# Deform neighbours by predicated copies, and two lower corners weighed on ScalarE: a four-layer convolution kernel

**Profiler page.** How to read it: one execution, slowest core, us unless ns; L and a number is a source line. 1 busy time by engine, 2 the same in 40 slices (tenths; PEclk the granted TensorE clock), 3 DMA queues, 4 the chain that set the end, 5 groups by cost and what they waited for, 6 DMA issues and landing times. The chain is left out here.

```text
span 10287.3 us, 87165 instructions
## 1 busy us (share of the span) xinstructions
PE 5564.9 (54%) x26226; PEld 3412.3 (33%) x26226; DVE 6521.4 (63%) x7085; ACT 2084.8 (20%) x3544; POOL 6285.6 (61%) x5206
## 2 busy tenths in 40 slices
PE   4544766577765546577765546577765632222121
PEld 3322224355532224355532224355522211111111
DVE  5799556699955446699955456699955433333333
ACT  1333222233302212233302212223302200000000
POOL 0000017677766547677766647677767557777777
PEclk7877787688876777788877777788877765555555
DMA  2000123322233423322233423322233323333333
GB/s 66 19 0 0 52 88 96 103 78 78 78 105 106 114 95 96 103 78 78 77 103 108 120 92 96 104 79 76 77 105 116 107 86 97 97 97 97 98 97 89
DMA packets 443196, 887.47 MB, mean 86 GB/s; under 512 B 119072, under 2 KB 268918, under 8 KB 439924
## 3 DMA queue, kind: packets, MB, share of 16 engines
q0 software_dynamic: 248832, 679.81, 22.4%
q1 hardware_dynamic: 190708, 129.65, 4.3%
q10 hardware_dynamic: 3456, 75.50, 1.8%
HBM read 763.04 MB, written 121.53 MB: 86 GB/s over the span
## 5 line engine op out<-in xcount | busy, mean ns | idle before, releaser
L633 POOL DMA_INDIRECT gathered_corners<-gather_table,metas x5184 | 6277.3, 1211 | 3978.3 <-issue 2926.9
L692 DVE TENSOR_TENSOR gathered_corners<-gathered_corners,metas 128x2304 f32<-128x2304 f32 x432 | 1105.2, 2558 | 1733.6 <-DMA gathered_corners<-gather_table,metas 1673.5
L1270 PE MATMUL ps<-ident,sampled 128*128 128x128 f32 (+1 forms) x2160 | 500.7, 384 | 2518.0 <-DVE sampled L697 2447.3
L1073 ACT COPY sampled_by_channel<-ps 128x512 f32<-128x512 f32 x576 | 336.7, 585 | 4581.1 <-PE ps L1270 3164.2
L1270 PEld LDWEIGHTS ps<-ident,sampled 128*128 128x128 f32 (+1 forms) x2160 | 332.9, 186 | 2747.6 <-issue 2482.9
L1341 PE MATMUL ps<-region,woff 128*128 (+1 forms) x3456 | 1182.1, 498 | 23.6 <-ACT region L1058 23.6
L1267 PE MATMUL ps<-ident,weighted_corners 128*128 128x128 f32 (+1 forms) x5760 | 855.6, 317 | 249.4 <-DVE weighted_corners L690 247.2
L1267 PEld LDWEIGHTS ps<-ident,weighted_corners 128*128 128x128 f32 (+1 forms) x5760 | 811.0, 219 | 334.7 <-issue 206.0
L861 DVE TENSOR_TENSOR work<-work 128x768 f32<-128x768 f32 x960 | 889.2, 954 | 17.7 <-ACT work L1136 11.1
L1341 PEld LDWEIGHTS ps<-region,woff 128*128 128x128 f32 x3456 | 654.6, 192 | 499.5 <-issue 49.2
L1254 PE MATMUL ps<-sampled_by_channel,w 128*64 128x256 f32 x2880 | 714.2, 467 | 28.3 <-ACT sampled_by_channel L1074 21.5
(11 more groups left out here) (205 smaller groups left out, 6909.4 us busy)
## 6 DMA issues: line engine op xcount, KB each, us to landing
gathered_corners<-gather_table,metas POOLq DMA_INDIRECT x5184
x_after_layer<-region ACTq DMA_DIRECT2D x8, 4608.0 KB, 12.7
gather_table<-tabst SPq DMA_DIRECT2D x192, 192.0 KB
region<-in_x_dram ACTq DMA_DIRECT2D x12, 1536.0 KB
region<-x_after_layer ACTq DMA_DIRECT2D x4, 4608.0 KB, 16.2
res<-x_after_layer SPq DMA_DIRECT2D x144, 128.0 KB
out_dram<-ob SPq DMA_DIRECT2D x144, 128.0 KB
indices_and_weights<-region SPq DMA_DIRECT2D x16, 810.0 KB, 4.9
```

The lines of the kernel that those rows point to most:

```text
L633: pool.indirect_dma_start(out=G[:, s % NG, k, :], out_offset=None, in_=table, in_offset=bass.IndirectOffsetOnAxis(ap=idx[:, s * KK + k:s * ...
L692: ch.own(ch.after().tensor_tensor(Gs, Gs, w.unsqueeze(2).to_broadcast([128, 4 * KK, C]), ALU.mult))
L1270: mm = pe.transpose(out_m, V[:, s % 2, 128 * m:min(128 * m + 128, KK * C)], ident[:, :])
```

**Starting point.**

| what | value |
|---|---|
| time, median of 3 runs (lowest to highest) | 10290.74 us (10277.66 to 10291.46) |
| time of the profiled execution; its span | 10289.03 us; 10287.3 us |
| busy: PE, DVE, ACT, POOL | 5564.9, 6521.4, 2084.8, 6285.6 us |
| last 1850 us (8420 to 10270): POOL, DVE, ACT busy | 1458.83, 678.42, 104.28 us |
| there, DVE L692 waiting for the gather's DMA | 902.6 us, 130 times |
| pass 0, deform tiles (415 to 1000): DVE, ACT, POOL busy of 585 us | 545.59, 185.23, 0 us |
| pass 3, deform tiles (6650 to 7460): DVE, PE, POOL busy of 810 us | 744.44, 606.62, 640.46 us |
| starts of the same sampling step (L690) in two tiles of pass 3 | 7056.73 and 7121.99 us |
| DVE idle before L861 for ScalarE's weights (L1136) in a tile of pass 0 | 0.92 us |
| the gather's instruction (L633): count, shortest, median, longest | 5184; 940, 946, 3309 ns |

**Computes.**

```python
# layer 1: every channel is sampled at its own shifted place, one value for each point
cy = jnp.clip(coords[..., 0], 0.0, h - 1); cx = jnp.clip(coords[..., 1], 0.0, w - 1)
y0, y1, x0, x1 = floor(cy), ceil(cy), floor(cx), ceil(cx)
v_t = dy * (v_rt - v_lt) + v_lt
v_b = dy * (v_rb - v_lb) + v_lb
out = dx * (v_b - v_t) + v_t
# layer 3: nine taps of four corners each, the corners shared by all channels
val = g00 * (1 - wy1) * (1 - wx1) + g01 * (1 - wy1) * wx1 + g10 * wy1 * (1 - wx1) + g11 * wy1 * wx1
out = einsum('bckhw,ock->bohw', val * mask[:, None], weight)
```

**Patch.** In a deform tile ScalarE no longer makes four weights; it makes a mask from the sign of the offset, two weights, and for each source row two default neighbours (negated differences). VectorE overwrites the defaults with the right-hand differences where the mask is set (`copy_predicated`, twice for each source row), multiplies both by their weights and adds. The weighing and the accumulation of a source row are issued during the next row. In the final stage VectorE multiplies only corners 0 and 1 of the nine taps; ScalarE multiplies corners 2 and 3 in 18 activations of 128 x 64, scaled by a copy of the weights, and VectorE waits for them before it adds.

```diff
@@ -228,9 +231,10 @@
         eq = T[:, 3 * CHUNK:5 * CHUNK]
         eqT = T[:, 5 * CHUNK:7 * CHUNK]
         u_, v_ = T[:, 0:DN], T[:, DN:2 * DN]
-        cx = T[:, 2 * DN:6 * DN].rearrange("p (b n) -> p b n", b=4)
+        near_w, far_w, right = (T[:, q * DN:(q + 1) * DN] for q in range(2, 5))
         hy = T[:, 6 * DN:8 * DN].rearrange("p (b n) -> p b n", b=2)
-        inner, prod, prod2, prod3 = (T[:, q * DN:(q + 1) * DN] for q in range(8, 12))
+        near = [T[:, q * DN:(q + 1) * DN] for q in (8, 9)]
+        far = [T[:, q * DN:(q + 1) * DN] for q in (10, 11)]
         steps_x = T[:, 12 * DN:].rearrange("p (h w) -> p h w", w=STEP_W)
         omT = T[:, 0:TILES * 54].rearrange("p (t j) -> p t j", j=54)
         cst_n, cst_0 = (2 * ROWS + 2) * PAD2, TILES * 54
...
@@ -689,7 +693,13 @@
                         w4 = w.rearrange("p (k q) -> p q k", q=4).unsqueeze(3).to_broadcast([128, 4, KK, C])
                         ins = ch.after().tensor_tensor(W[:].rearrange("p q (k c) -> p q k c", c=C), Gq, w4, ALU.mult)
                     else:
-                        ch.own(ch.after().tensor_tensor(Gs, Gs, w.unsqueeze(2).to_broadcast([128, 4 * KK, C]), ALU.mult))
+                        if prepare:
+                            ch.own(ch.after().tensor_tensor(Gs, Gs, w.unsqueeze(2).to_broadcast([128, 4 * KK, C]), ALU.mult))
+                        else:
+                            upper = G[:, b].rearrange("p k (q c) -> p k q c", c=C)[:, :, 0:2, :]
+                            w2 = w.rearrange("p (k q) -> p k q", q=4)[:, :, 0:2].unsqueeze(3).to_broadcast([128, KK, 2, C])
+                            ch.own(ch.after().tensor_tensor(upper, upper, w2, ALU.mult))
+                            v.wait_ge(lower_weighed, g * STEPS + (s + 1))
                         G2 = G[:, b]
                         ch.own(ch.after().tensor_tensor(G2[:, :, 0:2 * C], G2[:, :, 0:2 * C], G2[:, :, 2 * C:4 * C], ALU.add))
 
...
@@ -847,62 +857,58 @@
                                  clipped, t + 1)
 
                         around = pad2_1[:, bass.ds(y0, DROWS + 2 * R), :]
-                        ch.own(v.tensor_tensor(steps_x, around[:, :, 1:], around[:, :, :PAD2 - 1], ALU.subtract))
+                        ch.named(v.tensor_tensor(steps_x, around[:, :, 1:], around[:, :, :PAD2 - 1], ALU.subtract), steps_made, t + 1)
                         ch.named(ch.after().tensor_reduce(mx, T[:, 0:2 * DN], AX.X, ALU.max, apply_absolute_value=True), u_max, t + 1)
                         place(0)
                         v.wait_ge(max_tr, t + 1)
                         ch.own(ch.after().tensor_reduce(mxrow, ps[0:1, 4, 0:128], AX.X, ALU.max))
                         dst = pad1_2[:, bass.ds(y0 + 1, DROWS), 1:1 + HW]
 
-                        def product(ia, q, to, earlier):
-
+                        def row_weight(ia, earlier):
+
+                            v.wait_ge(hats_y, t * 5 + (ia + 1))
+                            to = dst if ia == 0 else rows(near[ia % 2])
+                            return ch.named(ch.at(earlier).tensor_tensor(to, rows(hy[:, ia % 2]), rows(near[ia % 2]), ALU.mult),
+                                            hat_used, t * 5 + (ia + 1 + 2))
+
+                        def accumulate(ia, earlier):
+                            ch.named(ch.at(earlier).tensor_tensor(dst, dst, rows(near[ia % 2]), ALU.add), chosen_free, t * 4 + (ia + 1))
+
+                        ch.after()
+                        whole = weighted_row = None
+                        for ia in range(2 * R + 1):
+                            n, f = near[ia % 2], far[ia % 2]
+                            straight = pad2_1[:, bass.ds(y0 + ia, DROWS), R:R + HW]
+                            v.wait_ge(defaults, t * 5 + (ia + 1))
+                            v.nop().then_inc(defaults_seen, 1)
+                            f_chosen = ch.own(v.copy_predicated(rows(f), rows(right).bitcast(I32), steps_x[:, ia:ia + DROWS, R + 1:R + 1 + HW]))
+                            n_chosen = ch.own(v.copy_predicated(rows(n), rows(right).bitcast(I32), steps_x[:, ia:ia + DROWS, R:R + HW]))
+                            if ia > 0:
+                                weighted_row = row_weight(ia - 1, whole)
                             if ia == 0:
-                                v.wait_ge(parts_x, t * 4 + PART_ORDER.index(q) + 1)
-                            return ch.own(ch.at(earlier).tensor_tensor(rows(to), rows(cx[:, q]), steps_x[:, ia:ia + DROWS, q:q + HW], ALU.mult))
-
-                        def combine(to, other, op, earlier):
-                            return ch.own(ch.at(earlier).tensor_tensor(to, to, other, op))
-
-
-
-
-                        b0, b1, b2, b3 = inner, prod, prod2, prod3
-                        free2 = free3 = ch.before
-                        product(0, 2, b0, ch.before)
-                        p1 = product(0, 1, b1, free2)
-                        for ia in range(2 * R + 1):
-                            straight = pad2_1[:, bass.ds(y0 + ia, DROWS), R:R + HW]
-                            product(ia, 3, b2, free2)
-                            p0 = product(ia, 0, b3, free3)
-                            right = combine(rows(b0), straight, ALU.add, p1)
-                            far_ones = combine(b2, b3, ALU.subtract, p0)
-                            near = combine(b0, b1, ALU.subtract, right)
-                            if ia < 2 * R:
-                                product(ia + 1, 2, b3, far_ones)
-                            whole = combine(b0, b2, ALU.add, near)
-                            if ia < 2 * R:
-                                p1 = product(ia + 1, 1, b1, near)
-                            v.wait_ge(hats_y, t * 5 + (ia + 1))
-                            to = dst if ia == 0 else rows(b2)
-                            free2 = free3 = ch.named(ch.at(whole).tensor_tensor(to, rows(hy[:, ia % 2]), rows(b0), ALU.mult),
-                                                     hat_used, t * 5 + (ia + 1 + 2))
-                            if ia > 0:
-                                free3 = ch.own(ch.at(free2).tensor_tensor(dst, dst, rows(b2), ALU.add))
+                                v.wait_ge(parts_x, t + 1)
+                            f_part = ch.own(ch.at(f_chosen).tensor_tensor(f, far_w, f, ALU.mult))
+                            if ia > 1:
+                                accumulate(ia - 1, weighted_row)
+                            n_part = ch.own(ch.at(n_chosen).tensor_tensor(n, near_w, n, ALU.mult))
+                            f_whole = ch.own(ch.at(f_part).tensor_tensor(rows(f), rows(f), straight, ALU.add))
+                            whole = ch.own(ch.at(f_whole).tensor_tensor(n, n, f, ALU.add))
                             place(ia + 1)
-                            b0, b2, b3 = b3, b0, b2
+                        weighted_row = row_weight(2 * R, whole)
+                        accumulate(2 * R, weighted_row)
 
...
@@ -1080,8 +1086,28 @@
                                 turned(g, s)
 
                 if not prepare:
+                    def weigh_lower(g, s):
+                        b = s % NG
+                        act.wait_ge(gathered[b], g * (KK * 16 * STEPS // NG) + KK * 16 * (s // NG + 1))
+                        if s == 0:
+                            weights = metas[:].rearrange("p e m -> p (e m)")[:, bass.ds(g % 2 * META + STEPS * KK, WTS)]
+                            ch.after()
+                            ch.own(nc.scalar.copy(wact[:, :], weights))
+                            ch.after()
+                        for k in range(KK):
+                            for q in range(2, 4):
+                                corner = G[:, b, k, C * q:C * q + C]
+                                n = (s * KK + k) * 4 + q
+                                ins = nc.scalar.activation(corner, corner, ACT.Identity, bias=zero[:, 0:1], scale=wact[:, n:n + 1])
+                        ins.then_inc(lower_weighed, 1)
+
                     with act.Fori(0, GROUPS) as g:
-                        steps_of(g, range(STEPS))
+                        for s in range(STEPS):
+                            weigh_lower(g, s)
+                            if s > 0:
+                                turned(g, s - 1)
+                        turned(g, STEPS - 1)
+                        ch.restart()
                     return
                 for i in range(3):
                     act.dma_start(R1[:, 3072 * i:3072 * i + 3072], xp[:, 3072 * i:3072 * i + 3072]).then_inc(x_loaded, 16)
...
@@ -1127,16 +1153,35 @@
                                 steps_of(j + G_TAPS[e], (s,))
 
                         act.wait_ge(clipped, t + 1)
-                        for n, q in enumerate(PART_ORDER):
-
-                            end, sign = (q - R + 1, -1.0) if q >= R else (R - q, 1.0)
-                            ch.after()
-                            ch.own(nc.scalar.activation(cx[:, q], v_, ACT.Relu, bias=taps[:, R - end:R - end + 1], scale=sign))
-                            ch.after()
```

(45 more changed lines are left out.)

**Estimate beforehand.** GpSimd was to set the pace in the final stage, VectorE in pass 0's deform tiles, with GpSimd nearly full in passes 1 to 3; gains of 90, 90 and 150 us took 10290.7 to 9960 us, range 9840 to 10190.

**Effect.** Run time went up by 3.5%.

The changed kernel takes 10643.61 us (median of 8 runs, 10625.85 to 10660.34) against 10283.14 us before (8 runs, 10265.28 to 10297.85): ratio 1.0351, interval 1.0339 to 1.0364. The profiled execution has a span of 10625.3 us, 338 us more than before.

What follows compares the result with a forecast made beforehand.

Steps and rivals of the forecast that it cites:

- beside dense VectorE work a gather takes 1.44 us: Deform tiles of passes 1 to 3: each gather costs 1.44 us plus 0.30 of issue, some 2.5 us a tile spare.
- a dearer copy as the rival: Predicated copy takes 1.82 us, eating the deform gain; with 0.58 us activations, about 10380 us; chance of slower 0.10.
- the 90 forecast: Deform tiles of pass 0, 12 of them: VectorE is the limit, 39 operations replace 49, gain 90 us.
- Passes 1 to 3, the size of the gain: 36 deform tiles: VectorE saves 8.7 us each, about 4.5 return as waiting for data; gain about 4 us each, 150 us.
- Final stage, the gathers held by VectorE: Halved multiplication leaves about 0.5 of 1.7 us stall, addition may block another gather, about 0.7; gain 90 us over 144 steps.
- Final stage, the activations: ScalarE's 18 activations, up to 0.26 us each, delay the addition by up to 5 us, which the second buffer covers.
- The sum: Gains of 90 us (final stage), 90 (pass 0) and 150 (passes 1 to 3): 330 us off 10290.7, so 9960.
- the sampled tiles: Deform tiles of passes 1 to 3: forecast gain 150 us, allowed to be anything from nothing to all of VectorE's saving.

**Why the prediction was wrong.**

I forecast 9960 us, 330 us less; it became 10643.6 us, 3.5% more. VectorE did lose the work (571 us of busy time), but of the stretches that changed it set the time only in the deform tiles of pass 0, 595 us long.

**The main cause: behind the predicated copies GpSimd's gathers are held for up to 5.9 us.** The deform tiles of passes 1 to 3 became 278 us longer. With each copy replaced by a multiplication of the same operands, which leaves the selection out, and nothing else changed, these stretches went from about 815 to 698 us each and the kernel from a ratio of 1.0351 to 1.0012. With the copies kept, and VectorE made to wait for the second one's completion, it was 697 us and 1.0033. In the changed kernel a gather that begins during the second copy passes over up to five boundaries between VectorE instructions, then VectorE waits for the gather's data: 161.0 us in pass 3's deform tiles, none before. The step that failed was "beside dense VectorE work a gather takes 1.44 us": that price was read beside 128x768 operations of the kind `tensor_tensor` and carried to an instruction that the trace before did not have. I did name a dearer copy as the rival, but as a longer one on VectorE, two products long. Its length was forecast right (0.92 us from its start to the next operation's, a product 0.87), which is why pass 0, where GpSimd does nothing, gained 93 us against the 90 forecast.

The Trainium skill ("SBUF — State Buffer", section "Who interferes with whom") says that VectorE and GpSimd share a pair of SBUF ports under an exclusive lock that is kept "for the whole instruction"; it says so of VectorE's 2-port modes, and that an instruction with two inputs in SBUF contends with GpSimd's reads. The trace agrees for the large multiplication: the gather that met it took 2.64 us and ended 0.82 us after it. It differs for the copies: the hold outlived the second copy by up to five instructions, and the gather took 5.88 us, so here the measurement decides. That this lock is what holds the gathers is not shown by any run.

**Passes 1 to 3, the size of the gain.** I put it at 4 us a tile, because GpSimd is nearly full there. That argument held, the size was high: with the hold removed in either way the stretch of 11 tiles takes about 698 us where it took 722, 2.2 us a tile, and VectorE waits 53 us for gathers in it. Three quarters of the 8.7 us that VectorE saves in a tile don't reach the time.

**Final stage, the gathers held by VectorE.** I forecast that the stall in a step falls from 1.7 us at one operation to about 1.2 us at two, 0.6 us gained in each of 144 steps. Measured: 1.83 to 1.26 us, and 12.6 us from one addition to the next instead of 13.0. That was right, away from a group's end.

**Final stage, the activations.** I put each at up to 0.26 us and said that the second buffer covers them. They take 0.33 us each in a row (18 in 6.07 us), VectorE waits 4.55 us for them in a step, and GpSimd issues on meanwhile: the price was low, the conclusion held in the changed kernel.

**Final stage, the missing term.** The sum had no term for the end of a group. There the finish waits for the projection to be reported, the next weighing waits behind the finish, and GpSimd, with both buffers full, idles 9.2 us (median). The finish began 15.5 us (median) after the projection's first matmul instead of 5.4, the median group grew from 52.0 to 57.4 us, and the stage by 173 us instead of losing 90. It isn't ScalarE's new work: with ScalarE kept idle until the projection was reported it was 15.8 us, and the kernel got slower still (ratio 1.0509). It goes with GpSimd's gathers: with GpSimd made to pause 5.3 us at each group's end the stage took 1916 us, and with one more VectorE operation of 2.56 us that holds one gather in each group's last step, 1877 us; in both the finish began after 4.9 to 6.4 us. So the stall that the change shortens had a use. In the second of these runs it was ScalarE's report that came late, 2.4 to 5.9 us after the recorded end of its activations in 31 of 36 groups, and GpSimd idled 128 us; so the lateness isn't TensorE's alone. By which resource the gathers delay these reports is open.

**The range and the chances.** The range was to cover a gain in the sampled tiles from nothing to all of it. Nothing of it would have been 10110 us by the sum, so the end at 10190 left 80 us for all else; slower had 0.10. Both halves of the change were treated as removing work beside a full GpSimd, and the only way back that I priced was a longer instruction. That the new instruction, or a shorter stall, could change how GpSimd and TensorE proceed had no share in it.

**What to carry to other kernels.**

Where GpSimd issues indirect DMAs beside VectorE and is nearly full, price an instruction new to the kernel by what it does to the gathers too, and look at the longest gather, not the median (in pass 3's deform tiles the median was 946 ns in the slow kernel and 1432 with the copies replaced, the longest 5.9 and 3.1 us). After predicated copies, one wait on their completion let GpSimd in again: it cost 9 us where GpSimd was idle and saved 352 us where it wasn't. When an engine's stall gets shorter, check at the next hand-over (here the end of a group) whether something else was using that time.

**What the runs showed of the hardware that was not expected.**

- After two predicated copies of 128x768 in a row, a waiting gather was not let in at the next boundary between VectorE instructions, though these follow at the same 0.87 us as before the change, where it was let in each of about 290 times. It got in at a boundary where the next operation waited for the one just before it (51 of 51), and took 5.88 us. A gather that began during the first of the two copies was let in right behind that copy (22 of 22, 1.3 to 1.6 us). A kernel with a single copy was not run.
- An operation added to VectorE made a stage shorter: 36 operations of 2.56 us, 126 us less.
- TensorE's projection in the changed kernel's final stage was reported some 15.5 us after its first matmul while the gathers ran on with no hold longer than about 0.9 us, and after 5 to 6 us where one was held some 1.5 us ahead of it, or GpSimd paused. Where the hold stood ahead of the projection, ScalarE's report of its activations came 2.4 to 5.9 us late instead, in 31 of 36 groups.
- In the kernel before, too, the finish began 3 to 11 us after the recorded end of the projection's last matmul, in 13 groups of the convolution part of passes 1 to 3. There a gather had been held 1.4 us ahead of most of them, and TensorE had the convolution's matmuls beside the projection; that it is the same lateness is not shown.
